# Attention on one core: the bf16 split of rotated queries and keys on GpSimd instead of VectorE, for batches 1 to 3

**Profiler page.** How to read it: one execution, slowest core, us unless ns; L and a number is a source line. 1 busy time by engine, 2 the same in 40 slices (tenths; PEclk the granted TensorE clock), 3 DMA queues, 4 the chain that set the end, 5 groups by cost and what they waited for, 6 DMA issues and landing times. The chain is left out here.

```text
span 624.9 us, 10773 instructions
## 1 busy us (share of the span) xinstructions
PE 523.7 (84%) x4128; PEld 295.1 (47%) x4128; DVE 312.8 (50%) x791; ACT 273.5 (44%) x470; POOL 155.2 (25%) x152
## 2 busy tenths in 40 slices
PE   4988989886699999991468898988988599999991
PEld 3654556443355656550244445535432245556451
DVE  4745888864353212215759676866823343222122
ACT  2856464622222752110156746666665321752110
POOL 7743656763106320005200000000000105320005
PEclk9989999987699999996679998998999899999997
DMA  6016132220582231002000000000000001331004
GB/s 227 3 26 220 33 141 92 85 92 8 226 368 79 90 94 50 18 26 68 0 2 1 1 1 1 2 0 1 1 1 1 2 0 68 93 102 43 25 27 134
DMA packets 24566, 38.32 MB, mean 61 GB/s; under 512 B 4544, under 2 KB 20672, under 8 KB 23488
## 3 DMA queue, kind: packets, MB, share of 16 engines
q1 hardware_dynamic: 22976, 33.38, 15.5%
q0 software_dynamic: 1536, 4.20, 2.1%
HBM read 25.63 MB, written 9.83 MB: 57 GB/s over the span
## 5 line engine op out<-in xcount | busy, mean ns | idle before, releaser
L863 ACT ACTIVATE att_probs<-att_sT 128x512 f32<-128x512 f32 x96 | 56.2, 598 | 34.9 <-PE att_sT L939 28.3
L453 PE MATMUL ffn_pd<-down_sb,ffn_hT 128*128 128x256 f32 x256 | 61.3, 382 | 2.8 <-ACT ffn_hT L398 2.7
L438 PE MATMUL ffn_gu<-gate_up_sb,ffn_xgT 128*128 128x512 f32 x128 | 58.4, 599 | 0.0
L438 PE MATMUL ffn_gu<-gate_up_sb,ffn_xnT 128*128 128x512 f32 x128 | 58.0, 596 | 0.0
L393 ACT ACTIVATE ffn_sg<-ffn_gu 128x512 f32<-128x512 f32 x36 | 21.7, 602 | 73.4 <-PE ffn_gu L438 61.4
L453 PEld LDWEIGHTS ffn_pd<-down_sb,ffn_hT 128*128 128x128 f32 x256 | 46.4, 190 | 13.9 <-issue 5.3
L250 DVE COPY ffn_xgT<-ffn_px 128x256 f32<-128x256 f32 x20 | 8.5, 424 | 77.6 <-PE ffn_px L527 77.6
L398 ACT ACTIVATE ffn_hT<-ffn_pt 128x512 f32<-128x512 f32 x36 | 21.5, 598 | 57.7 <-PE ffn_pt L550 57.7
L256 DVE TENSOR_TENSOR ffn_h<-ffn_sg,ffn_gu 128x512 f32<-128x512 f32 x36 | 24.7, 685 | 43.8 <-ACT ffn_sg L393 43.8
L776 DVE TENSOR_REDUCE att_top<-att_pf 128x2 f32<-128x512 f32 x64 | 40.5, 683 | 7.3 <-PE att_pf L924 6.9
L224 POOL DMA_INDIRECT ffn_yback<-slots_y,ffn_slot x16 | 15.7, 983 | 109.4 <-DMA slots_y<-ffn_yout 105.2
(11 more groups left out here) (291 smaller groups left out, 1042.6 us busy)
## 6 DMA issues: line engine op xcount, KB each, us to landing
gate_up_sb<-gate_up SPq DMA_DIRECT2D x6, 1024.0 KB, 5.1
down_sb<-down SPq DMA_DIRECT2D x1, 4096.0 KB, 20.4
gate_up_sb<-gate_up SPq DMA_DIRECT2D x1, 3072.0 KB, 11.1
ffn_xg<-slots_x SPq DMA_DIRECT2D x20, 128.0 KB, 2.0
slots_y<-ffn_yout SPq DMA_DIRECT2D x20, 128.0 KB, 1.7
slots_x<-zeros SPq DMA_DIRECT2D x1, 2176.0 KB, 9.5
gate_up_sb<-ssd_xdt SPq DMA_DIRECT2D x128, 16.0 KB, 1.8
ffn_rest_x<-slots_x SPq DMA_DIRECT2D x14, 128.0 KB, 2.3
```

Of the source, the lines that this page charges most:

```text
L438: mm = pe.matmul(gu[u][:, cols], lhsT(k), W["gate_up"][:, e, k, cols], start=(k == 0), stop=(k == KD - 1))
L453: mm = pe.matmul(pd[:, 0:D], hT[u][:, k, :], W["down"][:, e, k, :], start=(k == 0), stop=(k == KF - 1))
L863: act.activation(probs[g % PB][:, :], sT[g % SB][:, :], ACT.Exp).then_inc(probs_ready, 1)
```

**Starting point.**

- median of 3 runs: 627.46 us (626.63 to 629.2)
- the profiled execution: time / span: 626.69 us / 624.9 us
- busy over the span: PE, DVE, ACT, POOL: 523.7, 312.8, 273.5, 155.2 us
- busy from 340 to 500 us: PE, DVE, ACT, POOL: 134.45, 97.19, 98.85, 3.03 us

**Reference program.**

```python
B, T, D, H, HKV, HD = 4, 256, 256, 32, 8, 8
h = layernorm(x)
q, k, v = h @ wq.T, h @ wk.T, h @ wv.T        # 32 query heads, 8 key/value heads, 8 wide
q, k = rope(q), rope(k)
s = q @ k.T / sqrt(HD)                         # causal mask
x = x + (softmax(s) @ v) @ wo.T
```

**Modification.** For batches 1 to 3 the eleven operations after the rotation's products (the sum, the three-part split, and the copies into the rows of queries and keys) are issued by GpSimd, in a function `split_up`. For batch 0 VectorE still does them. VectorE keeps the rotation's products and the copy of V. GpSimd waits for the copy of V and for the query transposes that read the rows last; VectorE waits for the parts of the tile before, since ropeA and ropeB are single buffers.

```diff
+        def split_up(eng, own, b, t):
+            done = split_done if b >= 1 else dve_done
+            if b >= 1:
+                eng.wait_ge(*take_no(place("qkv", b, t, 0)))
+                eng.wait_ge(front_in_psum, place("qTb", b - 1, t, 1) + 1)
+            eng.tensor_tensor(ropeA[:, :], ropeA[:, :], ropeB[:, :], ALU.add).then_inc(done, own.step())
+            eng.wait_ge(done, own.n)
+            if TS * b + t >= 1:
+                eng.wait_ge(q1_copied, TS * b + t)
+            eng.tensor_copy(parts[:, 0, :], ropeA[:, :]).then_inc(done, own.step())
+            eng.wait_ge(done, own.n)
+            eng.tensor_tensor(ropeB[:, :], ropeA[:, :], parts[:, 0, :], ALU.subtract).then_inc(done, own.step())
+            eng.wait_ge(done, own.n)
+            eng.tensor_copy(parts[:, 1, :], ropeB[:, :]).then_inc(done, own.step())
+            eng.wait_ge(done, own.n)
+            eng.tensor_tensor(parts[:, 2, :], ropeB[:, :], parts[:, 1, :], ALU.subtract).then_inc(parts_ready, 1)
+            eng.wait_ge(parts_ready, TS * b + t + 1)
+            q2 = parts[:, 1, 0:H * HD].rearrange("p (h d) -> p h d", d=HD).unsqueeze(2).broadcast_to([P, H, 2, HD])
+            eng.tensor_copy(qs[:, t, :, 3 * HD:5 * HD].rearrange("p h (r d) -> p h r d", d=HD), q2).then_inc(done, own.step())
+            eng.tensor_copy(qs[:, t, :, 5 * HD:6 * HD], parts[:, 2, 0:H * HD].rearrange("p (h d) -> p h d", d=HD)).then_inc(done, own.step())
+            eng.memset(qs[:, t, :, TYPES * HD:TYPES * HD + 3], 0.0).then_inc(done, own.step())
+            kp = parts[:, :, H * HD:QK].rearrange("p r (h d) -> p h r d", d=HD)
+            eng.tensor_copy(ks[:, t, :, 0:3 * HD].rearrange("p h (r d) -> p h r d", d=HD), kp).then_inc(done, own.step())
+            eng.tensor_copy(ks[:, t, :, 3 * HD:5 * HD].rearrange("p h (r d) -> p h r d", d=HD), kp[:, :, 0:2, :]).then_inc(done, own.step())
+            eng.wait_ge(done, own.n)
+            eng.tensor_copy(ks[:, t, :, 5 * HD:6 * HD], kp[:, :, 0, :]).then_inc(rows_ready, 1)
...
@@ gpsimd, in the loop over the batches b, behind rstd
+                for t in range(TS if b >= 1 else 0):
+                    split_up(pool, own, b, t)
...
@@ vector, front(n), kind == "qkv"
+                    if b >= 1:
+                        dve.wait_ge(parts_ready, TS * b + t)
                     dve.tensor_tensor(ropeA[:, :], src[:, 0:QK], cosT, ALU.mult).then_inc(dve_done, own.step())
...
                     dve.tensor_copy(V[b % 3][:, t, :, 0:HD], ...).then_inc(tk, 1)
-                    (the eleven operations, as they stand in split_up, on dve)
+                    if b == 0:
+                        split_up(dve, own, b, t)
```

More of the change, by code:

```diff
@@ L620, in attention_stage @@
         taken = {"act": sem("taken_by_act"), "dve": sem("taken_by_dve")}
+        split_done = sem("split_done")
         parts_ready = sem("parts_ready")
@@ L693, in attention_stage @@
         block = ctx.enter_context(nc.Block())
+        def split_up(eng, own, b, t):
[24 more added lines that the diff above has]
+            eng.tensor_copy(ks[:, t, :, 5 * HD:6 * HD], kp[:, :, 0, :]).then_inc(rows_ready, 1)
         @block.gpsimd
         def _(pool):
+            own = Steps()
             for b in range(B):
```

**Predicted.** TensorE's fixed queue in the attention stretch, where it stops for other engines, was taken as the bound; about 13 us lost on five tiles, less 3 to 4 us, gave plus 9 us: 636.5 us, range 629 to 645.

**Outcome.** Run time went up by 1.9%.

The changed kernel takes 638.99 us (median of 4 runs, 637.91 to 639.96) against 627.76 us for the kernel before (4 runs, 626.63 to 629.2): ratio 1.0192, 95% interval 1.0151 to 1.0233, so 11.2 us slower by the medians.

A forecast was written before the change was run, and what follows sets the result against it.

The forecast's parts named there:

- The main cause: Attention stretch, TensorE's fixed queue: key transposes wait for the split's last copy, so rows some 4 us later stop TensorE longer.
- GpSimd's price: Split of one tile on GpSimd: estimated 6.5 to 7.5 us, where VectorE takes 3.1 us.
- The tiles: Key transposes behind the split: five tiles lose 1.5 to 4 us each, about 13 us; one of the last batch nothing.
- 3 to 4 us given back: Attention stretch: subtracted from the tiles' loss for maxima VectorE finishes sooner and for ScalarE work that catches up.
- One net: Tile split at 373.92 us: rows 2.8 us after L900 ran, less the stall removed ahead, net loss about 1.5 us.
- The relief of VectorE: VectorE loses 3.1 us of work six times; TensorE's 1.74 us idle ahead of L923, waiting for a maximum, should go.
- The work of ScalarE that was to catch up: ScalarE's share in the some 3 to 4 us subtracted, together with maxima that VectorE finishes sooner.

**Why the prediction was right, with three terms mis-sized.**

The forecast was 636.5 us (629 to 645), slower; measured were 638.99 us, 11.2 us more than before.

**The main cause is the one forecast.** TensorE goes through one fixed queue, the key transposes stand in it two slots behind the qkv product, and they can't start before the last copy of the split. GpSimd delivers it later, and TensorE stands: its waits for that copy went from 1.9 to 12.6 us, and its whole idle time in the attention stretch from 24.0 to 32.0 us, while its busy time stayed (132.3 and 131.9). With VectorE doing the whole split as before and only the signal that the rows are ready held back by about 2.6 us, the kernel took 640.67 us (ratio 1.0208, against 1.0192 for the change): the lateness alone is enough for the loss. With only the copies on GpSimd, rows a bit over 1 us late, it took 629.62 us, not clear of the noise; with the rows 1.7 us later still, each of three waits grew by 1.7 us and the kernel took 652.8 us. With the change and three of the key transposes moved one or two slots back in the queue it took 633.58 us.

**GpSimd's price was set too high.** 6.5 to 7.5 us a tile had been estimated by interpolation between additions of 128 and 512 columns and a guess for the casts and copies; it took 5.7 us, against VectorE's 3.1. Rows were to come some 4 us later; it was about 2.7 us (5.7 against 3.1, and the hand-over).

**The tiles were counted too dear.** Five tiles at 1.5 to 4 us, about 13 us, less 3 to 4 us given back, made 9. By the start of the same work after each tile, counted from the first qkv product of batch 1 (337.05 us before, 340.15 after), four tiles lost 1.5, 1.2, 2.4 and 1.9 us, 7.0 together; the other two, whose transposes stand further back, lost nothing there, where the forecast had spared only one. (With only these two on GpSimd the kernel nevertheless took 634.28 us against 627.02. Of that, 1.7 us show as idle time of TensorE in the attention stretch and 3.5 us as longer busy time; why it was so slow stays open.)

**One net was right by luck.** For the first tile of batch 2 the forecast put the rows 2.8 us behind the time at which the key transposes had run, and took off the stall for a maximum ahead of them to get 1.5 us. But that time, 378.24 us, already had the 1.74 us stall in it; by the forecast's own terms the net was 2.8. It measured 1.2 because the rows came 2.7 us later and not 4, and 1.25 us of slack lay between the last copy (376.99 us) and the transposes.

**The relief of VectorE was worth nothing that shows.** The 1.74 us wait for a maximum went away as forecast, and TensorE spent it in front of the transposes that follow: 3.66 us there, against 1.75 + 1.83 us with the signal late and VectorE not relieved. A wait taken away just ahead of a later and longer one in the same queue is no gain. With the key transposes moved back TensorE stood at that place for the rows of the maxima instead, 2.31 us against 1.74 and 0.31 in the kernel before. The work of ScalarE that was to catch up gave little: TensorE's waits for ScalarE in the stretch add up to about 12 us before and after. So the sum was 13 us where the tiles lost 7.0, and 3 to 4 us given back where next to nothing was; that the two together made 9, near the 8 of the waits, is partly luck.

**TensorE's clock was not in the sum.** Thirteen executions of the kernel before, with mean granted clocks from 0.937 to 0.953, took 623.7 to 631.2 us; a straight line through them falls by 3.6 us for each 0.01. The four of the changed kernel had 0.928 to 0.938, mean 0.9355, against 0.945: by that line an estimate of 3.4 us of the 11.2. The points scatter about it (correlation -0.70), and one of the changed kernel's four clocks, 0.928, lies below all of them. It fits what the waits leave over, but it isn't shown that the longer waits lowered the clock. In the pair of profiles the attention stretch was busy for the same time, and of the 3.4 us by which the attention began later, 2.4 are busy time of TensorE ahead of it (252.5 against 250.1 us), where the change does nothing. And the kernel with two tiles on GpSimd was at the lower level before the first of them was split (four products 2.77 instead of 1.45 us). So of 11.2 us about 8 are shown as TensorE's waits, and the rest stays between the clock, the stages ahead (305.07 against 301.72 us) and chance.

**What to carry to other kernels.**

Ahead of moving work to an idle engine, ask who waits for its result and how many slots behind it that one stands in its own queue: the price is the longer latency less the slack, once for each place without slack, however idle the new engine is. Moving only the five copies and the memset cost little (629.62 us), since the key transposes then started only 1.1 to 1.4 us later, at two places; with the arithmetic ahead of the copies moved too it was 2.7 us. If the producer must be slower, move its consumer back in the queue as well (633.58 against 638.99 us).

**What the runs showed of the hardware.**

VectorE and GpSimd held each other up when both worked from SBUF, the on-chip memory that holds the tiles (PSUM is the one that TensorE writes its results to). With VectorE at the split and GpSimd at operations of the same sizes beside it, VectorE's cast of 128x320 went from 326 to 806 ns on average and its 128x512 bf16 copy from 293 to 768, while the maxima, which VectorE reads from PSUM, stayed at 683 ns. GpSimd's subtractions in one such split took 0.98 to 1.05 us; the same subtraction took 0.88 us on average with only the signal late. In the changed kernel it shows once, on VectorE's rows of the maxima while GpSimd split:

```profile
381.90 0.55 DVE L799 TENSOR_SCALAR att_qs<-att_top 128x32 bf16<-128x32 f32 x1
382.48 0.61 DVE L801 SCALAR_TENSOR_TENSOR att_rest<-att_top,att_qs 128x32 f32<-128x32 f32 x1
```

They take 0.24 and 0.21 us undisturbed. The Trainium skill ("SBUF — State Buffer", section SBUF: two separate sides) says that the two engines share one port pair as an exclusive lock held for a whole instruction, taken by VectorE's two-port modes or with two SBUF inputs, and that the other fully blocks. These durations agree with it: the PSUM reads were untouched, and each of the small operations grew by 0.3 to 0.4 us, which is less than one of GpSimd's operations. The cast behind them grew alike (0.53 against 0.24 us); at the other seven such places in the changed kernel the three kept their times.

TensorE's granted clock can differ a good deal from profile to profile for the same products: the attention stretch of the kernel with only the signal late ran at 0.92 and 140.3 us of busy time, that of the kernel before at 0.98 and 132.3. What moved the clock is not shown.
